# Both ends of an attention and gated-FFN kernel rearranged: the first batch's preparation and the last batch's finish

**Profile.** The page is one execution under the profiler, slowest core; times in us unless marked ns, Lnnn a source line. Parts: engine busy times, 40 slices in busy tenths (PEclk is TensorE's granted clock), DMA queues, the critical chain, the costliest instruction groups (busy, mean ns, idle before and its releaser), DMA issues.

```text
span 1781.9 us, 25471 instructions
## 1 busy us (share of the span) xinstructions
PE 1569.5 (88%) x8384; PEld 664.7 (37%) x8384; DVE 1227.4 (69%) x3444; ACT 1091.3 (61%) x2167; POOL 590.4 (33%) x878
## 2 busy tenths in 40 slices
PE   3479798999989998999999998999999998899876
PEld 1223333443334433443344433443334432343242
DVE  1488687777877688767877688767877678666123
ACT  2226566765767467665767567675767566665733
POOL 2633344511444025420444026420554016210300
PEclk9769989999999999999999999999999999999978
DMA  2513624340354204550344304550344204400300
GB/s 87 165 59 103 174 63 125 114 128 1 127 130 127 72 13 149 152 143 1 121 121 132 83 2 149 137 167 1 116 114 133 70 1 151 126 13 1 109 13 24
DMA packets 106100, 165.70 MB, mean 93 GB/s; under 512 B 11120, under 2 KB 88048, under 8 KB 99824
## 3 DMA queue, kind: packets, MB, share of 16 engines
q1 hardware_dynamic: 105968, 164.07, 31.3%
HBM read 87.23 MB, written 76.02 MB: 92 GB/s over the span
## 4 chain that ended last, share of the span: by engine, by line
PE 60%; ACT 12%; DVE 10%; POOL 7%; issue 5%; DMA 5%; SPq 1%; ACTq 0%; POOLq 0%; DVEq 0%
PE ps L861 58%; ACT prob L632 5%; DVE ps L755 3%; DVE mx L759 2%; DMA rec<-recip_dram 2%; POOL prob L525 2%; POOL raw L497 2%; ACT prob L685 2%; DMA xn<-in_x 1%; POOL res L537 1%; ACT xn L606 1%; POOL rot L505 1%; DVE swp L727 1%; DVE swp L729 1%; POOL parts L492 1%
## 5 line engine op out<-in xcount | busy, mean ns | idle before, releaser
L632 ACT ACTIVATE prob<-ps 128x512 f32<-128x512 f32 (+1 forms) x1280 | 641.9, 559 | 184.4 <-PE ps L861 179.0
L755 DVE CUSTOM_DVE_ANT_0 ps<-ps,mask 128x128 f32<-128x128 f32 (+3 forms) x1024 | 479.1, 516 | 248.2 <-PE ps L861 245.9
L861 PE MATMUL ps<-KS,QS 96*128 96x512 bf16 (+3 forms) x1536 | 458.1, 338 | 60.6 <-DMA QS<-q_stack_dram 20.8
L525 POOL TENSOR_SCALAR_AFFINE_SELECT prob<-prob 128x256 f32<-128x256 f32 (+1 forms) x384 | 193.2, 508 | 884.5 <-ACT prob L632 884.3
L861 PE MATMUL ps<-QS,KS 99*128 99x512 bf16 (+3 forms) x1536 | 427.2, 334 | 53.9 <-ACT prob L632 41.2
L759 DVE TENSOR_REDUCE mx<-ps 128x1 f32<-128x512 f32 x512 | 324.0, 682 | 84.8 <-PE ps L861 83.1
L861 PE MATMUL ps<-prob,V 128*32 128x512 f32 (+3 forms) x3072 | 321.9, 507 | 25.4 <-ACT osb L624 17.6
L861 PEld LDWEIGHTS ps<-KS,QS 96*128 96x128 bf16 x1536 | 144.8, 99 | 424.4 <-issue 103.5
L861 PEld LDWEIGHTS ps<-QS,KS 99*128 99x128 bf16 x1536 | 141.2, 99 | 232.8 <-ACT prob L632 142.2
L861 PE MATMUL ps<-oT,w_s 128*128 128x512 f32 x384 | 187.1, 610 | 0.0
L861 PE MATMUL ps<-prob,w_s 64*128 64x256 f32 (+2 forms) x576 | 166.4, 483 | 14.4 <-ACT prob L685 9.0
(11 more groups left out here) (86 smaller groups left out, 1562.1 us busy)
## 6 DMA issues: line engine op xcount, KB each, us to landing
KS<-k_stack_dram SPq DMA_DIRECT2D x32, 768.0 KB, 6.2
QS<-q_stack_dram SPq DMA_DIRECT2D x32, 768.0 KB, 9.3
q_stack_dram<-parts SPq DMA_DIRECT2D x32, 384.0 KB, 2.6
k_stack_dram<-parts SPq DMA_DIRECT2D x32, 384.0 KB, 2.6
heads_dram<-osb SPq DMA_DIRECT2D x24, 512.0 KB, 3.4
xn<-in_x SPq DMA_DIRECT2D x8, 1024.0 KB, 7.1
q_stack_dram<-parts SPq DMA_DIRECT2D x32, 256.0 KB, 3.0
k_stack_dram<-parts SPq DMA_DIRECT2D x32, 256.0 KB, 2.9
```

The lines of the kernel that those rows point to most:

```text
L525: g.affine_select(out=block_in, in_=block_in, compare_op=ALU.is_ge, fill=0.0, base=0, pattern=[[0, 2], [0, n], [1, P]], channel_multiplier ...
L632: a.activation(prob[:, buffer(b, step, pair), h % 2, 0:w], ps[:, s_bank(n), 0:w], ACT.Exp, scale=float(D) ** -0.5).then_inc(s_free, 1)
L755: v.tensor_tensor_reduce(out=bank, in0=bank, in1=mask[:, off:off + w], scale=1.0, scalar=NEG, op0=ALU.add, op1=ALU.max, accum_out=dst).the ...
L861: return t_.matmul(dst, lhsT, rhs, start=first, stop=last)
```

**Timings so far.**

| what | value |
|---|---|
| time, median of three runs | 1774.26 us |
| the profiled execution's own time | 1783.64 us |
| its span, and mean granted TensorE clock | 1781.9 us, 0.954 |
| busy share of PE, DVE, ACT, POOL | 88%, 69%, 61%, 33% |
| DVE on one unit with a mask (line 755), mean of 1024 | 516 ns |
| DVE on one unit without (line 759), mean of 512 | 682 ns |
| one record of a 128x512 network matmul (line 861), mean of 384 | 610 ns |
| PE busy by slice of 44.5 us, in tenths, slices 1 to 5 | 3, 4, 7, 9, 7 |
| the same, slices 37 to 40 | 9, 8, 7, 6 |

**Reference program.**

```python
q, k = _apply_rope(q, cos, sin), _apply_rope(k, cos, sin)
att = softmax(where(causal, (q @ k.T) * D ** -0.5, -inf))
x = x + (att @ v) @ Wo + bo                     # q, k, v from layernorm(x) @ Wqkv
out = layernorm(x)
gf = global_net(out.mean(axis=1))               # three small layers, one value for each batch
for _ in range(3):
    tf = coupling_net(out)                      # 256 -> 256 -> 128 -> 64 -> 1, GELU, sigmoid
    out = out + (0.1 + 2 * r * (0.7 * gf + 0.3 * tf - 0.5)) * twist(out)
x = x + out
```

**Patch.** At the start: batch 0's x is loaded first and the weights behind it, each engine waits only for the load that it uses, and the memset of V is behind the other constants. In frames -2 and -1 the preparation goes through five banks (3 to 7) in turn in place of one; all eight rotations of batch 0 stand in ticks 0 to 14 of frame -1 and V in 15 to 18, ahead of the units; both first stacks are loaded at tick 14. Frame -1 now has 62 units (eight a tick in ticks 20 to 25, then one a tick), and frame 0 has 130. The norm of batch 1 is placed behind the dense units. At the end: the last batch's bias is added at ticks 35 to 37 in place of 37 to 39; in frame 8 the projection, the transposes of the second norm and the final transposes use four banks (0, 1, 2, 7) in turn, the first chunk's norm stands ahead of the last two projections, and the first network layers of chunk 0 are moved to ticks 9 and 12. Every batch's output is stored in four pieces, one for each final add.

```diff
+BANK7_M1 = {2 * k: ("rope", NEXT, k) for k in range(8)} | {15 + k: ("v", NEXT, k) for k in range(4)}
+BANK7_M1 |= {26: ("turn", NEXT, 0)} | {34 + k: ("xn", LATER, k) for k in range(4)}
+BANK7_B = {5: ("wo", PAST, 0), 6: ("wo", PAST, 1), 8: ("ln2", PAST, 0), 9: ("ln2", PAST, 1), 10: ("wo", PAST, 2),
+           11: ("wo", PAST, 3), 16: ("ln2", PAST, 2), 17: ("ln2", PAST, 3)} | {22 + k: ("y", PAST, k) for k in range(4)}
+def bank_at(b, t):
+    if b == B:
+        return (0, 1, 2, 7)[list(BANK7_B).index(t) % 4]
+    return 3 + EARLY.index((b, t)) % 5 if b < 0 else 7
+FFN_B = {9: FFN[0:2], 12: FFN[2:3]}
-N_0 = 72
-T_0 = 27
+UNITS_M1 = [0] * F_AT + [8] * 6 + [1] * 14
+UNITS_0 = [5] * 7 + [5] * 15 + [4] * 5
+STACKS_M1 = [(14, NEXT, 0), (14, NEXT, 1)]
-OUT_STORE, RES_LOAD = 29, 32
+OUT_STORE = {23: 0, 25: 1, 26: 2, 28: 3}
+OUT_STORE_B = {23 + m: m for m in range(4)}
+BO_LAST = {35: range(3), 36: range(3, 6), 37: range(6, 8)}
+STATS_M1, AGGR_M1, RSTD_M1 = {26: range(3), 27: range(3, 6), 28: range(6, 8)}, 28, 29
+APPLY_M1 = {30: range(2), 31: range(2, 4), 32: range(4, 6), 33: range(6, 8)}
+LN2_RSTD_B, LN2_APPLY_B = {7: 0, 12: 1}, {7: 0, 8: 2, 13: 4, 14: 6}
...
-            for dst, src in ((wqkv_s, wqkv), (wo_s, wo), (w1_s, w1), (w2_s, w2), (gw1_s, gw1)):
-                sp.dma_start(dst[:], src.rearrange("(t p) n -> p t n", p=P)).then_inc(w_ld, 16)
...
+            load_x(0)
+            sp.dma_start(wqkv_s[:], wqkv.rearrange("(t p) n -> p t n", p=P)).then_inc(qkv_ld, 16)
+            for dst, src in ((cos_s, cos_t), (sin_s, sin_t)):
+                sp.dma_start(dst[:], src).then_inc(rot_ld, 16)
...
+            def store_out(b, m):
+                sp.wait_ge(y_add, 4 * b + m + 1)
+                sp.dma_start(out_v[b:b + 1, :, 2 * m:2 * m + 2].rearrange("o p t c -> (o p) t c"),
+                             res[:, 2 * m:2 * m + 2]).then_inc(y_st, 16)
...
+                    for bank in range(3, 7):
+                        bank7_free(bank)
...
+                for item in FFN_B.get(t, ()) if b == B else ():
+                    layer_in(b, item)
```

More of the change, by code:

```diff
@@ L127 @@
 assert N_F + N_L + N_T == AB
-N_0 = 72
-T_0 = 27
+UNITS_M1 = [0] * F_AT + [8] * 6 + [1] * 14
+UNITS_0 = [5] * 7 + [5] * 15 + [4] * 5
+N_0, T_0 = sum(UNITS_M1), len(UNITS_0)
+assert N_0 + sum(UNITS_0) == AB
 def share(n, ticks, i):
@@ L262, in program @@
         w_ld = sem("w_ld")
+        qkv_ld = sem("qkv_ld")
+        rot_ld = sem("rot_ld")
         consts = sem("consts")
+        v_ones = sem("v_ones")
         k_ones = sem("k_ones")
@@ L435, in tick @@
                     shift(*turned)
-                u = rope_unit(t, PART2)
+                u = rope_unit(b + NEXT, t, PART2)
                 if u is not None and live(b + NEXT):
                     store_parts(b + NEXT, u)
-                for first, whose, g in STACKS:
+                for first, whose, g in STACKS if b >= 0 else STACKS_M1:
                     if t == first and live(b + whose):
                         load_stack(b + whose, g)
-                if t == OUT_STORE and live(b + PAST):
-                    store_out(b + PAST)
+                stores = OUT_STORE_B if b == B else OUT_STORE
+                if t in stores and live(b + PAST):
+                    store_out(b + PAST, stores[t])
                 if t == RES_LOAD and live(b):
@@ L498, in rope @@
                         .then_inc(rp_rem, 1)
-                u = rope_unit(t, COS)
+                u = rope_unit(b, t, COS)
                 if u is not None:
                     c = rope_tile(u)[2]
+                    if b == 0 and u == 0:
+                        pool.wait_ge(rot_ld, 32)
                     pool.wait_ge(prep_ev, prep_at(b, "rope", u))
@@ L533, in tick @@
                     causal(b, t)
-                if live(b) and t in BO:
+                bias = BO_LAST if b == B - 1 else BO
+                if live(b) and t in bias:
+                    if b == 0:
+                        pool.wait_ge(w_ld, 16 * 8)
                     pool.wait_ge(r_ld, 16 * (b + 1))
-                    for n in BO[t]:
+                    for n in bias[t]:
                         g.tensor_tensor(res[:, n], res[:, n], bo_s[:], ALU.add).then_inc(r_bo, 1)
-                if live(b + PAST) and t in LN2_RSTD:
-                    c = LN2_RSTD[t]
+                roots = LN2_RSTD_B if b == B else LN2_RSTD
+                if live(b + PAST) and t in roots:
+                    c = roots[t]
                     std(2 * (b + PAST) + c, 1, slice(4 * c, 4 * c + 4), n2_mv, n2_rs)
-                if live(b + LATER) and t == RSTD:
+                if live(b + LATER) and t == (RSTD_M1 if b == -1 else RSTD):
                     std(b + LATER, 0, slice(0, TB), n1_mv, n1_rs)
@@ L544, in tick @@
                     rope(b + NEXT, t)
-                if b == -1 and t == F_AT - 1:
-                    pool.wait_ge(rp_p2, 4)
+                if b == -2 and t == RSTD:
+                    pool.wait_ge(n1_rs, 4)
                     g.memset(KS[ROWS:ROWS_S], 1.0).then_inc(k_ones, 1)
@@ L576, in from_bank7 @@
                 elif kind == "v":
+                    if batch == 0 and k == 0:
+                        act.wait_ge(v_ones, 1)
                     a.activation(V[:, batch % 2, 2 * k:2 * k + 2, :, 0:D],
@@ L585, in from_bank7, with negate @@
                 elif kind == "turn":
[L586 to L588 removed]
+                    negate(batch, k, bank_at(b, t))
+            def negate(b, g, bank):
                 act.wait_ge(m_T, NG * b + g + 1)
[L590 removed]
+                a.activation(shf[:, 0], ps[0:HG * TB, bank, 0:P], ACT.Copy, scale=-1.0).then_inc(m_cp, 1)
             def split(b, t):
[L593 removed]
+                u = rope_unit(b, t, PART0)
                 if u is not None:
@@ L609, in norms @@
             def norms(b, t):
-                if live(b + PAST) and t in LN2_APPLY:
-                    n, f = LN2_APPLY[t], b + PAST
+                products = LN2_APPLY_B if b == B else LN2_APPLY
+                if live(b + PAST) and t in products:
+                    n, f = products[t], b + PAST
                     for q in (n, n + 1):
@@ L614, in norms @@
                 if live(b + LATER):
-                    for q in APPLY.get(t, ()):
+                    for q in (APPLY_M1 if b == -1 else APPLY).get(t, ()):
                         apply(b + LATER + 1, 0, xn, q, n1_rs, n1)
@@ L655, in tick, with layer_out @@
                 from_bank7(b, t)
+                for item in FFN_B.get(t, ()) if b == B else ():
+                    if item == FFN[0]:
+                        a.activation(table[:, 0:1], power[:, 0:1], ACT.Gelu)
+                    layer_out(b + PAST, item)
+            def layer_out(f, item):
+                k, c, layer, half = item
+                if item == (0, 0, 3, 0):
+                    act.wait_ge(g_mm, 3 * f + 1)
+                    a.activation(gh[:, 0:1], ps[:, 7, 0:1], ACT.Gelu, bias=col[:, GB1:GB1 + 1],
+                                 scale=1.0 / T).then_inc(g_act, 1)
+                if item == (0, 1, 1, 0):
+                    act.wait_ge(g_mm, 3 * f + 2)
+                    a.activation(gh[0:F3, 1:2], ps[0:F3, 7, 1:2], ACT.Gelu, bias=col[0:F3, GB2:GB2 + 1])\
+                        .then_inc(g_act, 1)
+                if item == (0, 0, 4, 0) and live(f + 2):
+                    act.wait_ge(rp_p2, 8 * (f + 2) + 4)
+                if item == (0, 0, 4, 0):
+                    act.wait_ge(g_mm, 3 * f + 3)
+                    a.activation(gco[:, 0:1], ps[:, 7, 2:3], ACT.Tanh, bias=half4[:, 1:2], scale=0.5)\
+                        .then_inc(g_act, 1)
+                act.wait_ge(f_mm, f_at(f, k, layer, c, half))
+                if layer == 1:
+                    a.activation(h1[:, c, half], ps[:, 3 + 2 * c + half, :], ACT.Gelu,
+                                 bias=col[:, B1 + half:B1 + half + 1]).then_inc(f_act, 1)
+                elif layer == 2:
+                    a.activation(h2[:, c], ps[:, 3 + 2 * c, :], ACT.Gelu, bias=col[:, B2:B2 + 1])\
+                        .then_inc(f_act, 1)
+                elif layer == 3:
+                    a.activation(h3[:, c, 0:HW], ps[:, 4 + 2 * c, 0:HW], ACT.Gelu,
+                                 bias=col[:, B3:B3 + 1]).then_inc(f_act, 1)
+                else:
+                    a.activation(gate[:, c].rearrange("p (q n) -> p q n", q=2),
+                                 ps[:, 3 + 2 * c:5 + 2 * c, 0:HW], ACT.Tanh, bias=half4[:, 0:1],
+                                 scale=0.5).then_inc(f_act, 1)
+                    act.wait_ge(f_act, f_at(f, k, 4, c))
+                    act.wait_ge(g_co, 4 * (f + 1))
+                    a.activation(gate[:, c], gate[:, c], ACT.Identity, bias=gco[:, 3:4], scale=gco[:, 4:5])\
+                        .then_inc(f_gate, 1)
@@ L657, in network @@
             def network(b):
                 f = b + PAST
-                if live(f):
+                if f == 0:
+                    act.wait_ge(w_ld, 16 * 8)
```

(108 more changed lines are left out.)

133 lines of the change are left out of this document (52 added, 81 removed).

**Estimate beforehand.** The prediction took batch 0's preparation chain to bound the start, with middle frames unchanged and PE bounding the network at the end. 16 us at the start plus 12.5 at the end made 28.5, so 1745 us, range 1731 to 1759.

**Effect.** Run time went down by 1.6%.

The changed kernel took 1748.17 us (median of four runs, 1744.90 to 1751.19) beside 1776.53 us for the kernel before (four runs). The ratio is 0.984, with a 95% interval of 0.981 to 0.987: 28 us faster. The profiled execution took 1747.41 us with a span of 1745.7 us, at a mean granted clock of 0.957.

What follows compares the result with a forecast made beforehand.

Steps and rivals of the forecast that it cites:

- Scores start 22 us earlier: Start: scores begin near 110 us instead of near 132, 22 us earlier, through earlier preparation and a lighter frame -1.
- the predicted 66 us: Start: all eight rotations end near 66 us with the first stacks already landed, so units start about 16 us sooner.
- POOL does not set the pace: Start: the prediction claimed the opposite, that POOL sets the pace of preparation at over 4 us for each rotation.
- The forecast of 43 us from the first unit to the scores: Frame -1: 62 units at 0.52 to 0.68 us each, with batch 1's norm, take about 43 us.
- Five banks and the order of the constants: Start: claimed to give some 5 us, besides about 6 us of earlier preparation from loading x first.
- Ten more units in frame 0: Frame 0: DVE is nearly full there, so ten more units give back 6 us of the start's gain.
- The bias adds: End: POOL's bias adds sit in the chain of the last causal products; moving them frees 4 us.
- Four banks and the smaller last store: End: four banks shorten final transposes and adds by 4 us; a last store a quarter as large saves 2 to 3.
- The early layers: End: chunk 0's first two layers, 7 us of PE work, move into the heads wait; with the bias move, 6 us.
- 12.5 were predicted: End: the whole end was claimed to gain 12 to 13 us, entered in the sum as 12.5.
- The start was predicted at 16 us: Start: net gain of 16 us, from scores 22 us earlier less 6 us given back in frame 0.

**Why the prediction was right, and where its terms were wrong.**

The predicted 1745 us and the measured 1748 agree because two errors cancel, which is luck: the start gave more than was forecast and the end less. The main cause of the outcome is that batch 0's scores start 26 us sooner, since x is loaded first and its preparation no longer waits at one PSUM bank. With the new start alone the kernel took 1754.9 us beside 1777.4, ratio 0.987, and in the trace of the full change the first exponential stands at 108.3 us in place of 134.4. With the new end alone it took 1768.6 us, ratio 0.996. (The forecast's own subtraction is off by 0.3 us: 1774.3 less 28.5 is 1745.8.)

- **Scores start 22 us earlier.** Near in size, 26.1 us were measured (the scores of before began at 134.4 us, and not near 132). The way there was only partly right. Units did start near the predicted 66 us (at 68.0) and scores near 110 (at 108.3). But POOL does not set the pace, and the rotations did not end near 66 us: they came every 6.2 us and not every 4, and the last ended at 88.9 us, behind a wait of 15 us for a slow store. One turn of the chain of waits shows what sets the 6.2 us:

```profile
42.57 0.61 ACT raw L627
43.30 0.74 DVE swp L794
44.06 1.49 DVE swp L796
45.58 0.70 DVE rot L804
46.29 0.63 ACT parts L652
46.92 0.53 ACT parts L656
47.52 1.16 POOL parts L538
48.76 0.61 ACT raw L627
```

  ScalarE's copy of a projection waits for POOL to free one of three buffers, VectorE waits for that copy, ScalarE's parts wait for VectorE, and POOL for the parts. POOL itself works 3.6 us in each turn and is idle 2.5. The forecast of 43 us from the first unit to the scores came near (40.3) though its path was another: the dense units were done at 92.8 us, and the second x, loaded as the last rotation ended, was then waited for. That store, those rotations and that load were not in the sum.
- **Five banks and the order of the constants are worth some 5 us.** This is the most mis-sized term. With one bank in the new order the kernel took 1771.1 us in place of 1748.2, and its first exponential came at 131.2 us in place of 108.3. While a store of rotated parts is slow to land beside 3 MB of first stacks, ScalarE waits for it; its copies of V stand behind this wait, and with one bank TensorE may not begin the next V projection, nor the units behind it. Moving V's projections ahead of that wait, with one bank still, brought the first exponential back to 113.1 us and the time to 1754.9. With x first and five banks but the old order it came at 114.9 us and the time was 1753.2; the new order with one bank and the weights first gained nothing (135.4 us, 1778.1, with the new end, which by itself was worth 6.6 us). So the new order pays only with something that keeps V out of the wait, and adds 6.6 us to the 19.5 that x first and five banks give in the old one.
- **Ten more units in frame 0 give back 6 us.** Wrong. From the first exponential to the first network mark it took 241.2 us before and 239.0 after, with single executions that differ by 3 to 4 us: 236.8 to 241.2 us in the four kernels with 120 units in frame 0 (88 or 92 of them in this stretch), and 239.0 to 242.1 in the six with 130 (100 in this stretch). The means are 238.7 and 240.5, so they cost some 2 us there. The timed runs with 120 units on top of the change, 1743.5 us, aren't told apart from 1748.2. VectorE's high busy share in frame 0 was no proof that it bounds the frame.
- **The bias adds free 4 us.** The mechanism was right and the size was not. They left the chain, but the last products then began 48.6 us after the last table load, with the output stored in one piece, beside 49.8 before. That is 1.2 us, so most of the adds had not set the end of that stretch.
- **Four banks and the smaller last store are worth 6 to 7 us.** Nearly right. From the last network layer to the end it took 11.6 us in place of 17.2 (1745.7 less 1734.14, and 1781.9 less 1764.66), which is 5.7 us: 3.9 up to the last final add, where 4 were forecast, and 1.8 behind it, where 2 to 3 were.
- **The early layers are worth 6 us with the bias, so 2 us themselves.** From the last products to the last layer it took 75.7 us in place of 76.7, a gain of 1.0. The layers were in fact taken off the network, which gained 2.8 us, but they kept the last projections back, so that the network began 1.8 us later. And TensorE was granted only 0.50 to 0.57 in the stretches behind the waits of the norms (1666 to 1678 and 1690 to 1696 us), near or at its lower level (1.2 GHz), as it had been in the kernel before (0.50 to 0.68).
- **Left out: what stores in pieces do in frame 7.** They cost 4.6 us there in this trace, and 2 to 5 us over the seven kernels that have them. Three pieces, issued ahead of a small store of reciprocals, delay the store of heads that ScalarE's copy waits for. TensorE stands for 3 us and is granted 0.52 for the next 6. With one store for each of batches 0 to 6 the end stage took 136.8 us in place of 140.5, though the whole time, 1746.9 us, isn't told apart from 1748.2.

The end by its terms is 1.2 - 4.6 + 1.0 + 5.7 = 3.3 us, where 12.5 were predicted, and 143.8 less 140.5 is 3.3. The start was predicted at 16 us and is 28.3 by the first network mark of these two traces, or 23.5 us (20 to 27) by the timed runs of the start alone. The forecast sum held; its split did not.

**What to carry to other kernels.**

Where preparation goes through one PSUM bank, look at what stands ahead of each copy out of it in the copying engine's order: one wait for a store there stops TensorE too. Here more banks, or an earlier place for the copies, took most of it away. An order that gains nothing by itself may gain much with the resource that it lacks, so parts of a rearrangement are to be tried together as well as one by one. A large store cut into pieces may land earlier (at the very end 3.1 us behind the last add in place of 4.9), but pieces that go out ahead of a small transfer on the chain delay that one. Here that was seen in the last batch's frame; in the middle frames no cost showed.

**What the runs showed of the hardware that was not expected.**

- POOL's fill of KS, three partitions of 16384 bf16 elements, took 13.75 us, and its fill of V, 128 partitions of 8192 float32 elements, 6.92 us. Both are 1.2 elements of a partition in a ns, though the two fills differ in the number of partitions and in the width of an element. The fill of three rows holds the first rotation in the new start until 26.6 us, though its input was there at 20.7. No run moved this fill alone, so what it costs the whole time is open.
- A store of rotated parts of 128 KB, issued at 62.5 us behind four loads of 768 KB, landed 14.7 us after its issue, at 77.2 us; stores of this size with little beside them took 3.2 us. The last of the four loads, issued at 60.7 us, landed 14.2 us later, at 74.9. The Trainium skill, "DMA: Bandwidth & Descriptors", section "Queues, rings and completion order", says that each DMA engine takes the descriptors of a ring in their order; it does not promise that transfers complete in that order. All these transfers are issued by SyncE, and the trace agrees: behind the last load (74.9 us) the three stores of this rotation, of 384, 256 and 128 KB, land in the order of their issue, at 75.5, 75.8 and 77.2 us.
